# A selective scan on one core: R's rows 516 apart, Cs and dl placed inside longer tiles, and half of one scan input moved from VectorE to POOL

## What was changed

R gets rows of 516 elements in place of 513, of which 513 are used as before. Cs begins two elements into a longer tile, and dl three in place of one. The scan input of quad 3 is split: VectorE makes blocks 0 and 1, and POOL blocks 2 and 3, after its product of quad 0. The waits count the additional POOL step.

```diff
-BY_POOL = {2: 1, 4: 2, 5: 3}
+BY_POOL = {2: 1, 3: 2, 4: 3, 5: 4}
+OURS = {3: 2}
...
-        R = sb("R", [128, QUADS, QUAD, S])
-        flat = R[:, :, :, :].rearrange("p s q t -> p (s q t)")
+        rows_of_R = sb("R", [128, QUADS, QUAD, S + 3])
+        R = rows_of_R[:, :, :, 0:S]
+        flat = rows_of_R[:, :, :, :].rearrange("p s q t -> p (s q t)")
...
-        Cs = sb("Cs", [128, 2, 2, T])
-        dl = sb("dl", [LOW, W2 + 16])[:, 1:1 + W2]
+        Cs = sb("Cs", [128, 4 * T + 16])[:, 2:2 + 4 * T].rearrange("p (h w t) -> p h w t", h=2, w=2)
+        dl = sb("dl", [LOW, W2 + 16])[:, 3:3 + W2]
...
+            def rest(k, s):
+                n = OURS[s]
+                h, w = LOWS[s]
+                pool.wait_ge(scanned.sem, scanned.at(k, QUAD * (s + 1 - NDBU)))
+                pool.wait_ge(b_in[h], count(k, 16, 16))
+                pool.wait_ge(u_in[0], count(k, 16, 16))
+                nc.gpsimd.tensor_tensor(D[:, s % NDBU, n:QUAD, :], us[:, n:QUAD, :],
+                                        Bs[:, h, w, :].unsqueeze(1).to_broadcast([128, QUAD - n, T]),
+                                        ALU.mult).then_inc(dbu_p.sem, 1)
...
                     product(g, 0)
+                    rest(g, 3)
                     inputs(g, 4)
...
-                nc.vector.tensor_tensor(D[:, s % NDBU, :, :], low(us, s),
-                                        PB[:, :].unsqueeze(1).to_broadcast([128, QUAD, T]), ALU.mult)\
+                n = OURS.get(s, QUAD)
+                nc.vector.tensor_tensor(D[:, s % NDBU, 0:n, :], us[:, 0:n, :],
+                                        PB[:, :].unsqueeze(1).to_broadcast([128, n, T]), ALU.mult)\
                     .then_inc(dbu_d.sem, steps_to(k, s))
...
+                if s in OURS and q == OURS[s]:
+                    dve.wait_ge(dbu_p.sem, dbu_p.at(k, BY_POOL[s]))
```

More of the change, by code:

```diff
@@ L277, in build @@
         b_put = Progress("b_put", 3)
-        dbu_d, dbu_p = Progress("dbu_d", 3), Progress("dbu_p", 3)
+        dbu_d, dbu_p = Progress("dbu_d", 3), Progress("dbu_p", 4)
         scanned = Progress("scanned", BLOCKS)
@@ L496, in spread_du @@
                     sp_eng.wait_ge(dbu_d.sem, dbu_d.at(k - 1))
-                sp_eng.wait_ge(dbu_p.sem, dbu_p.at(k - 1, 1 + 2 * n))
+                sp_eng.wait_ge(dbu_p.sem, dbu_p.at(k - 1, 2 + 2 * n))
                 spread(k, 1, n, us, u_in)
@@ L506, in load_b @@
                 sp_eng.wait_ge(dbu_d.sem, dbu_d.at(k - 1, 2 + n))
-                sp_eng.wait_ge(dbu_p.sem, dbu_p.at(k - 1, 2 + n))
+                sp_eng.wait_ge(dbu_p.sem, dbu_p.at(k - 1, 3 + n))
                 sp_eng.dma_start(Bs[:, n, :, :].rearrange("p w t -> p (w t)"),
```

## What the kernel has to compute

```python
dA = jnp.exp(delta[..., None] * A)
dBu = delta[..., None] * Bm[:, :, None, :] * u[..., None]
def step(h, inp):
    dA_t, dBu_t, C_t = inp
    h = dA_t * h + dBu_t
    y = jnp.einsum('ben,bn->be', h, C_t)
    return (h, y)
```

## Where the time went without the edit

| | before |
|---|---|
| median of 3 runs | 2664.6 us |
| the profiled execution, its span | 2667.2 us, 2665.4 us |
| VectorE (DVE) busy | 2601.9 us, 98% |
| POOL busy | 2442.1 us, 92% |
| ScalarE (ACT) busy | 2393.7 us, 90% |
| TensorE (PE) busy, mean granted clock | 2178.6 us, 82%, 0.919 |
| VectorE's wait for ScalarE's decays | 15.5 us in 29 waits |
| POOL's idle time ahead of its scan inputs, products with Cs | 94.8 us, 38.8 us |
| POOL's waits for VectorE at the start and in the end (L620, L677) | 27.1 us; 40.6 us and 17.0 us |

### One profiled run, no edit

The page is one execution under the profiler, slowest core; times in us unless marked ns, Lnnn a source line. Parts: engine busy times, 40 slices in busy tenths (PEclk is TensorE's granted clock), DMA queues, the critical chain, the costliest instruction groups (busy, mean ns, idle before and its releaser), DMA issues.

```text
span 2665.4 us, 34179 instructions
## 1 busy us (share of the span) xinstructions
PE 2178.6 (82%) x9844; PEld 784.5 (29%) x9844; DVE 2601.9 (98%) x2503; ACT 2393.7 (90%) x3971; POOL 2442.1 (92%) x654
## 2 busy tenths in 40 slices
PE   6677778788888888888888888888888888888868
PEld 3222223222323323323222323323323323322323
DVE  7999999999999999999999999999999999999996
ACT  5767777999999999999999999999999999999977
POOL 4999998999999999999999999999999999999981
PEclk8888878989899989999999899999899999999979
DMA  6455455556556556555555556556556555565543
GB/s 256 155 181 182 152 186 168 181 189 195 194 191 193 194 189 206 183 192 197 189 198 191 189 193 202 183 198 194 185 201 198 179 197 191 181 194 191 173 126 81
DMA packets 171161, 494.44 MB, mean 186 GB/s; under 512 B 23040, under 2 KB 44672, under 8 KB 154144
## 3 DMA queue, kind: packets, MB, share of 16 engines
q1 hardware_dynamic: 170976, 492.25, 55.9%
HBM read 400.28 MB, written 91.88 MB: 185 GB/s over the span
## 4 chain that ended last, share of the span: by engine, by line
POOL 68%; issue 27%; PE 2%; DMA 1%; DVE 1%; POOLq 0%; ACT 0%; SPq 0%; DVEq 0%; ACTq 0%
POOL R L651 41%; POOL D L640 23%; POOL du L633 4%; DMA R<-ths 1%; PE G L1430 1%; PE Y L1430 0%; DMA Bs<-bc_d 0%; PE PB L1430 0%; POOLq L639 0%; DVE h L1409 0%; DVE R L1194 0%; PE DA L1430 0%; DMA out<-xt 0%; PE G L1643 0%; PE G L1464 0%
## 5 line engine op out<-in xcount | busy, mean ns | idle before, releaser
L1194 DVE TENSOR_TENSOR_SCAN R<-DA,R,D 128x512 f32<-128x512 f32 x1344 | 1640.5, 1262 | 11.8 <-ACT DA L824 11.7
L651 POOL TENSOR_TENSOR R<-R,Cs 128x2048 f32<-128x2048 f32 x383 | 1592.6, 4174 | 38.8 <-DVE R L1194 37.3
L824 ACT ACTIVATE DA<-ds,kept_w 128x512 f32<-128x512 f32 x1536 | 1050.7, 687 | 199.5 <-DVE R L1194 182.6
L640 POOL TENSOR_TENSOR D<-us,Bs 128x2048 f32<-128x2048 f32 x193 | 735.4, 3811 | 94.8 <-DVE R L1194 86.7
L1178 DVE TENSOR_TENSOR D<-us,PB 128x2048 f32<-128x2048 f32 x191 | 431.1, 2257 | 5.6 <-ACT PB L810 5.6
L1507 PE MATMUL Y<-R,kept_w 128*32 128x512 f32 x2048 | 291.0, 661 | 15.5 <-POOL R L651 15.5
L1464 PE MATMUL G<-un,wcv 96*128 96x512 f32 x512 | 263.8, 662 | 20.5 <-ACT rs L835 10.6
L1194 DVE TENSOR_TENSOR_SCAN R<-DA,D 128x512 f32<-128x512 f32 x192 | 222.0, 1200 | 3.8 <-ACT DA L824 3.8
L1430 PE MATMUL G<-sq,kept_w 96*96 96x512 f32 (+1 forms) x256 | 156.1, 694 | 79.5 <-ACT h L887 48.7
L1511 PE MATMUL Y<-R,kept_w 128*32 128x256 f32 x2048 | 153.0, 421 | 17.2 <-POOL R L651 13.1
L1467 PE MATMUL G<-un,wcv 96*64 96x256 f32 x1024 | 165.5, 452 | 0.0
(11 more groups left out here) (223 smaller groups left out, 3238.5 us busy)
## 6 DMA issues: line engine op xcount, KB each, us to landing
Bs<-bc_d SPq DMA_DIRECT2D x128, 512.0 KB, 5.2
us<-lo_d SPq DMA_DIRECT2D x64, 1024.0 KB, 6.9
ds<-lo_d SPq DMA_DIRECT2D x64, 1024.0 KB, 5.7
Cs<-bc_d SPq DMA_DIRECT2D x128, 512.0 KB, 4.9
us<-hi_d SPq DMA_DIRECT2D x64, 512.0 KB, 7.1
ds<-hi_d SPq DMA_DIRECT2D x64, 512.0 KB, 4.7
lo_d<-dl SPq DMA_DIRECT2D x64, 256.0 KB, 2.0
lo_d<-du SPq DMA_DIRECT2D x64, 256.0 KB, 2.0
```

What stands on the lines that cost most here:

```text
L640: nc.gpsimd.tensor_tensor(shaped(D[:, s % NDBU, :, :], s), low(us, s) if s in LOWS else high(us), of_states(Bs, s), ALU.mult).then_inc(don ...
L651: nc.gpsimd.tensor_tensor(shaped(R[:, s, :, 0:T], s), shaped(R[:, s, :, 1:S], s), of_states(Cs, s), ALU.mult).then_inc(hc_done.sem, 1)
L824: nc.scalar.activation(DA[j % NDA][:, :], ds[:, i, :], ACT.Exp, scale=A[:, j:j + 1]).then_inc(exp_done.sem, 1)
L1194: nc.vector.tensor_tensor_scan(R[:, s, q, 1:S], DA[j % NDA][:, :], D[:, s % NDBU, q, :], before, ALU.mult, ALU.add).then_inc(scanned.sem, 1)
```

## Timing with the edit

Run time went down by 1.8%.

The kernel after the change takes 2616.2 us (median of four runs, 2615.23 to 2619.04), the kernel before 2664.4 us (2664.15 to 2668.15). The ratio is 0.9815, with a 95% interval of 0.9803 to 0.9827: 48.3 us less.

The account below looks back on a forecast made before the run. VectorE, busy for 98% of the span, was taken to set the pace: 1.06 us less in each of 64 chunks, 68 us at most, of which ScalarE leaves 0.8 us a chunk, 51 us; predicted 2613 us, range 2590 to 2638.

Parts of the forecast that it names:

- What VectorE gives up: VectorE's quad 3 scan input: half moves to POOL, some 1.06 us less in each of 64 chunks, 68 us at most.
- What POOL can bear: POOL takes the half input, about 128 us in all; products at 3.1 to 3.8 us free 140 us or more.
- The picture behind it: POOL's products with Cs: rows of 516 and Cs two further on give one distance, no two operands equal modulo four.
- What ScalarE takes back: ScalarE's decays: a margin of 0.4 us against VectorE's 1.06 us leaves 0.8 us a chunk, 51 us over 64.
- the forecast place: Third of seven scans from 1263.72, starting about 1266.10; its decay ends at 1265.71, a margin of 0.4 us.
- The other side: POOL's products not quickened by the new distances: 2570 us of work plus 115 us outside, about 2685 us; slower 0.09.

## Afterwards

### Why the prediction was right, and where a step of it missed

**The time.** 2613 us with a range of 2590 to 2638 was forecast, and 2616.2 us was measured. The main cause is as forecast: VectorE sets the pace and has 67.9 us less to do (its scan inputs take 363.2 us in place of 431.1), while POOL, which took this work over, has become quick enough to stay off the path. Neither half does it by itself. The split with the old placement took 2660.3 us, bound by POOL; the new placement without the split took 2662.3 us, with POOL waiting 148 us longer for VectorE; both together took 2616.2 us. Beside the first two the kernel before took 2666.3 us.

That VectorE sets the pace was taken from its busy share, 98%, and this held against what the page of before says of the chain that ended last:

```profile
POOL 68%; issue 27%; PE 2%; DMA 1%; DVE 1%; POOLq 0%; ACT 0%; SPq 0%; DVEq 0%; ACTq 0%
```

With the placement alone POOL had 154 us less to do, and the kernel gained only 4 us. TensorE's granted clock does not explain the gain by itself either: its mean over the profiled execution went from 0.919 to 0.934 with the change, but it was 0.928 with the split alone, at 2660.3 us.

**What VectorE gives up.** Forecast: a half scan input of about 1.2 us, 1.06 us saved in each of 64 chunks, 68 us at most. Measured: 1194 ns, and 67.9 us in all.

**What POOL can bear.** That POOL's speed hangs on where its operands lie was read from three rates in the trace of before, and holds. The picture behind it, that no two of the three operands may be equal modulo four, was wrong in its part on the output. The scan input's output D has rows of 513 and so passes through all four positions modulo four; still it takes 3.82 us, exactly as long as the product whose three operands never coincide. Everything measured fits the distance of the two inputs instead. With R read one element before Cs (counted modulo four, in their own tiles) the product took 3817 ns, one element past Cs 4544 ns; with rows of 513, which give four blocks four distances, it took 4174 ns, about the mean of the two (4181). Scan inputs (us at the start of its tile, Bs one element into its own) and du after the change have the first distance at other positions, and they are fast too; du before had the second, and was slow. A distance of two, and none at all, were not run alone. So the estimate of 3.1 to 3.8 us for a product was too hopeful at its low end, for which no row of the trace stood, and what was freed, 137 us on the products, is a little under the 140 us forecast. It did no harm, as POOL needed only a part of it.

**What ScalarE takes back.** ScalarE writes a decay ahead of each of VectorE's scans. Forecast: at the third of the seven scans in a row that follow quad 3's first ones, ScalarE's decay is done only 0.4 us early, so that of the 1.06 us about 0.8 remain in a chunk. The size held: over the 53 chunks from the tenth on, the chunks of the two traces differ by 44.4 us, 0.84 us each. The place did not: this is the step that missed, and that the size came out right from the wrong place is in part luck. VectorE waits at the first scan of quad 3: 0.13 us in a plain chunk (one without ScalarE's once-a-batch work), 0.28 and 0.43 us in two of each eight, which have such work, and 0.34 us in the first chunk of an image. At the forecast place there is no wait, since ScalarE was itself being paced by VectorE there. In the trace of before, a plain chunk's first two decays of quad 3, and the decay next to that of the forecast place, read

```profile
1137.37 0.68 ACT L824 ACTIVATE DA<-ds,kept_w 128x512 f32<-128x512 f32 x1
1138.49 0.69 ACT L824 ACTIVATE DA<-ds,kept_w 128x512 f32<-128x512 f32 x1 [0.44 <-DVE R L1194]
...
1146.28 0.69 ACT L824 ACTIVATE DA<-ds,kept_w 128x512 f32<-128x512 f32 x1 [0.18 <-DVE R L1194]
```

and after the change

```profile
1116.52 1.28 ACT L837 ACTIVATE DA<-ds,kept_w 128x512 f32<-128x512 f32 x2
...
1124.50 0.69 ACT L837 ACTIVATE DA<-ds,kept_w 128x512 f32<-128x512 f32 x1 [0.18 <-DVE R L1210]
```

The 0.44 us are gone and ScalarE does the same stretch in 7.98 us (1116.52 to 1124.50) where it took 8.91 us, so about half of the 0.93 us was in gaps too short to be listed. The chunk that the forecast was read from had no wait listed on this stretch at all; its two ends read, before and after,

```profile
1257.70 1.40 ACT L824 ACTIVATE DA<-ds,kept_w 128x512 f32<-128x512 f32 x2
...
1265.02 0.69 ACT L824 ACTIVATE DA<-ds,kept_w 128x512 f32<-128x512 f32 x1
```

```profile
1234.32 1.29 ACT L837 ACTIVATE DA<-ds,kept_w 128x512 f32<-128x512 f32 x2
...
1241.12 0.69 ACT L837 ACTIVATE DA<-ds,kept_w 128x512 f32<-128x512 f32 x1
```

It took 7.32 us and now takes 6.80: ScalarE had slack inside what looked like an unbroken run. The real limit lies ahead of it, in the row of ScalarE's other work that ends with the bias of the second layer. With that bias (0.7 us) left out, the kernel took 2603.3 us and a plain chunk 38.86 us in place of 39.00, which shows it.

**The start, which was not forecast.** The first chunks gain nothing. Six of them, from 70.32 to 310.39 us in the trace of before and from 69.86 to 309.53 us in that of after, take 240.07 and 239.67 us. In one of them VectorE's timeline after the change has

```profile
140.83 2.46 DVE L1210 TENSOR_TENSOR_SCAN R<-DA,R,D 128x512 f32<-128x512 f32 x2 [1.55 <-ACT DA L837]
```

and ScalarE's, just ahead of the decay that VectorE waits for,

```profile
139.53 0.69 ACT L776 ACTIVATE raw<-G,kept_w 128x512 f32<-128x512 f32 x1 [2.53 <-PE G L1480]
```

ScalarE waits for TensorE's convolution there, and VectorE's freed time becomes a longer wait: between 70 and 350 us its waits for decays rose from 8.2 to 13.5 us. This costs about 6 us of the 68, and is read from the traces alone; no run took that wait away. Against it, three chunks between 310 and 434 us give 5.3 us, most of it in the one that took 43.84 us before and 39.52 us after; it varied between the other kernels too (41.05 us with the placement alone), and waits for TensorE stand in it before the change, so I don't count it as the change's doing.

**The other side.** The strongest way to a slower kernel was that products don't quicken: then about 2685 us. The split with the old placement is that case, and took 2660.3 us: right about what would bind, 25 us too dark in the size. POOL was busy for 2559.8 us where 2570 was summed: 6.8 us since its instructions ran a little shorter than before (a product 4164 in place of 4174 ns), the rest since their ends and starts overlap. It was idle for 98.5 us where 115 was taken, for which the rows ahead of the prediction show only 84.7 us (27.1, 40.6 and 17.0).

### What to carry to other kernels

Before work is moved to an engine that is nearly as busy as the one relieved, find what makes its own instructions slow: here the placement of the operands took 0.36 us off each product (0.7 us lie between the two distances), and without it the same move of work gained 6 us in place of 48. The engine with the largest share of the chain that ended last need not be the one to relieve: a run that quickens it alone tells. A saving on the engine that sets the pace pays until the next engine's row of work ahead of a short buffer; look for that row where the other engine last had to wait, and remember that an engine with no listed waits may still be paced by another, through gaps too short to be listed. For a forecast of an engine that becomes the limit, use the distances between starts, not the sum of durations.

### What the runs showed of the hardware that was not expected

A product of two SBUF tiles of 128x2048 float32 on POOL took 3817 or 4544 ns, with nothing changed but the start of one input, 8 bytes earlier. The position of the output made no difference that these traces show. By du's three sizes before the change (727 ns for 256 elements, 1269 for 512, 1813 for 768) an instruction has a fixed part of some 0.18 us, so the two rates are about 1.77 and 2.13 ns an element. The product of half size in the last chunk (two rows of R) fits the same split: 1998 ns at the good distance, 2347 ns at the bad one, and 2182 ns with rows of 513.

The Trainium skill, GPSIMD Engine Reference, section "Elementwise — side-by-side cycle accounting", gives 4497 ns for a tensor_tensor add of 2048 fp32 elements on GpSimd, and calls about 2.6 cycles an element the floor of two-input operations. The measurement decides: at the bad distance this product, a multiply, took 4544 ns, close to that figure, but at the good one 3817 ns, so the figure is no floor for it.
